# Reordering the work of the next sample inside a cross-attention loop

**Trace summary.** One profiled execution on the slowest core, in us unless ns is written; L12 is line 12 of the kernel. 1 busy time (PEld: TensorE's weight loads), 2 busy tenths in 40 slices (PEclk: granted clock), 3 DMA queues, 4 the chain that ended last, 5 costly groups with the idle time before them and its releaser, 6 DMA issues. The chain is left out here.

```text
span 4189.2 us, 72516 instructions
## 1 busy us (share of the span) xinstructions
PE 3589.1 (86%) x31360; PEld 2387.9 (57%) x31360; DVE 2325.6 (56%) x2671; ACT 1356.0 (32%) x1764; POOL 1396.8 (33%) x892
## 2 busy tenths in 40 slices
PE   6899999997556469999999999999999989565677
PEld 3566666664222245777777878777778645222224
DVE  3566566663299772444444444444444234798972
ACT  1455555554154010222222222222222111444430
POOL 4344444440089110111111111111111001596971
PEclk8899999998789779999999999999999998687999
DMA  6455555541422032111111111111111210221211
GB/s 183 125 138 138 151 139 141 144 122 44 69 68 73 27 118 77 32 44 37 45 38 45 38 45 38 46 38 43 41 40 40 89 58 3 79 81 55 81 48 38
DMA packets 216517, 303.62 MB, mean 72 GB/s; under 512 B 64856, under 2 KB 161688, under 8 KB 214792
## 3 DMA queue, kind: packets, MB, share of 16 engines
q1 hardware_dynamic: 216200, 299.00, 24.6%
HBM read 245.38 MB, written 53.10 MB: 71 GB/s over the span
## 5 line engine op out<-in xcount | busy, mean ns | idle before, releaser
L1336 POOL TENSOR_TENSOR D_ctx_lo<-D_ctx_raw,D_ctx_hi 128x1904 fp32r<-128x1904 f32 x64 | 255.0, 3985 | 1291.0 <-ACT D_ctx_hi L1330 1291.0
L580 DVE TENSOR_REDUCE A_mxc<-A_psX 128x2 f32<-128x768 f32 (+2 forms) x512 | 489.3, 990 | 255.9 <-PE A_psX L610 253.6
L800 ACT ACTIVATE A_probs<-A_psE 128x1024 f32<-128x1024 f32 (+1 forms) x416 | 426.5, 1025 | 316.6 <-PE A_psE L824 310.6
L1354 ACT ACTIVATE D_V<-D_psY 119x384 f32<-119x384 f32 x224 | 110.0, 491 | 842.5 <-PE D_psY L1421 842.5
L1370 DVE TENSOR_REDUCE D_mxc<-D_psE 128x4 f32<-128x1904 f32 (+1 forms) x128 | 242.3, 1893 | 190.6 <-PE D_psE L1440 190.3
L1652 ACT ACTIVATE D_probs<-D_psE 119x2048 f32<-119x2048 f32 x112 | 210.6, 1880 | 420.0 <-PE D_psE L1779 420.0
L234 POOL TENSOR_TENSOR ES_dBx<-E_du,E_Bn 128x512 f32<-128x512 f32 x256 | 317.0, 1270 | 70.7 <-POOLq L49 69.0
L1421 PE MATMUL D_psY<-D_wv_hi,D_ctx_hi 128*119 128x384 f32 (+1 forms) x896 | 314.6, 351 | 16.5 <-DVE D_K_lo L1365 9.0
L1697 DVE TENSOR_TENSOR D_acc<-D_acc,D_probs 119x1024 f32<-119x1024 f32 x96 | 117.7, 1226 | 354.3 <-ACT D_probs L1652 354.3
L1793 PE MATMUL D_psO<-D_probs,D_V 119*32 119x256 f32 (+1 forms) x5376 | 313.3, 381 | 0.0
L1421 PE MATMUL D_psY<-D_wv_hi,D_ctx_lo 128*119 128x384 f32 (+1 forms) x896 | 302.1, 337 | 0.0
(11 more groups left out here) (310 smaller groups left out, 7364.9 us busy)
## 6 DMA issues: line engine op xcount, KB each, us to landing
D_ctx_raw<-in_ctx SPq DMA_DIRECT2D x48, 952.0 KB, 5.2
A_land<-in_ctx SPq DMA_DIRECT2D x32, 768.0 KB, 5.0
A_land<-in_ctx SPq DMA_DIRECT2D x16, 1024.0 KB, 5.5
E_Bn<-bc_scratch SPq DMA_DIRECT2D x64, 256.0 KB, 3.6
E_Cn<-bc_scratch SPq DMA_DIRECT2D x64, 256.0 KB, 3.4
k_scratch<-A_Khl SPq DMA_DIRECT2D x32, 384.0 KB, 5.6
A_Kst<-k_scratch SPq DMA_DIRECT2D x64, 192.0 KB, 3.5
A_land<-in_ctx SPq DMA_DIRECT2D x16, 642.0 KB, 4.4
```

The costliest lines, as they stand in the source:

```text
L580: nc.vector.tensor_reduce(mxc[:, u % 4, :, u // 4], psX[:, x % 2, :, 0:w], axis=AX_X, op=ALU.max).then_inc(x_free, 1)
L800: nc.scalar.activation(probs[0:KW[k], n % NPR, :, :].rearrange("p h q -> p (h q)"), psE[0:KW[k], :], ACT.Exp, scale=HD ** -0.5).then_inc(e ...
L1336: nc.gpsimd.tensor_tensor(ctx_lo[c][:, :, 0:w], ctx_raw[c][:, :, 0:w], ctx_hi[c][:, :, 0:w].bitcast(F32), ALU.subtract).then_inc(lo_done[c ...
```

**Timings so far.**

- time, median of 3: 4190.78 us (4185.1 to 4190.97)
- the profiled execution, its own time: 4190.97 us
- its span in the profile: 4189.2 us
- mean granted TensorE clock: 0.938
- PE busy: 3589.1 us (86%)
- DVE busy: 2325.6 us (56%)
- ACT busy: 1356.0 us (32%)
- POOL busy: 1396.8 us (33%)

**Task.**

```python
def _L1_xattn_ref(latents, context, Wq, Wk, Wv, Wo):
    H, KV, HD = (16, 4, 96)
    G = H // KV
    hidden = jnp.concatenate([context, latents], axis=1)   # 1601 + 64 rows
    q = (latents @ Wq.T).reshape(b, q_len, H, HD)
    k = (hidden @ Wk.T).reshape(b, s_len, KV, HD)
    v = (hidden @ Wv.T).reshape(b, s_len, KV, HD)
    ...
    scores = jnp.einsum('bkgqd,bksd->bkgqs', q, k) * scale
    attn = jax.nn.softmax(scores.astype(jnp.float32), axis=-1).astype(q.dtype)
    out = jnp.einsum('bkgqs,bksd->bkgqd', attn, v)
    ...
    return out @ Wo.T
```

**Modification.** The list `Y`, ScalarE's order, VectorE's order and TensorE's order for the pass over sample j are changed together. On TensorE, `maxima` 0 moves ahead of `weigh(j, 3)` and `maxima` 1 ahead of `values` 0; keys, values and scores of the middle part change places; `maxima` 2 moves ahead of `weigh(j, 6)`; the three `keys` of chunk 2 and of chunk 3 are made in a row, with `maxima` 4 and `maxima` 5 behind them, and `values` 3 follows `maxima` 5. VectorE and ScalarE take their work in the matching order. Every instruction stays, with the same operands.

```diff
--- before.py
+++ after.py
@@ -1244,9 +1244,9 @@
         Y += values_of(j, 12, 13)
         n = j + 1
         if n < B:
-            Y += keys_of(n, 0) + values_of(n, 0) + keys_of(n, 1)[:2] + values_of(n, 1) + keys_of(n, 1)[2:]
-            Y += values_of(n, 2) + keys_of(n, 2) + values_of(n, 3) + keys_of(n, 3) + values_of(n, *range(4, 9))
-            Y += [("R", n)] + values_of(n, 9, 10, 11)
+            Y += keys_of(n, 0) + values_of(n, 0) + keys_of(n, 1)[:1] + values_of(n, 1) + keys_of(n, 1)[1:]
+            Y += values_of(n, 2) + keys_of(n, 2) + keys_of(n, 3) + values_of(n, *range(3, 9)) + [("R", n)]
+            Y += values_of(n, 9, 10, 11)
         else:
             Y += [("P", u) for u in range(NPAIR)]
     nth_y = {key: n for n, key in enumerate(Y)}
@@ -1665,9 +1665,9 @@
                     if nxt < B:
                         value_out(act, nxt, 0)
                     exponentials(j, 4)
-                    exponentials(j, 5)
                     if nxt < B:
                         value_out(act, nxt, 1)
+                    exponentials(j, 5)
                     exponentials(j, 6)
                     if nxt < B:
                         for k in range(2, 11):
@@ -1721,25 +1721,19 @@
                         keys_out(dve, link, nxt, 0, n - 1)
                     read_maxima(dve, nxt, 0)
                     read_maxima(dve, nxt, 1)
-                    keys_out(dve, link, nxt, 1, 0)
-                    add_up(j, 4)
-                    keys_out(dve, link, nxt, 1, 1)
-                    add_up(j, 5)
-                    add_up(j, 6)
-                    keys_out(dve, link, nxt, 1, 2)
+                    for n in range(4, 7):
+                        add_up(j, n)
+                        keys_out(dve, link, nxt, 1, n - 4)
                     read_maxima(dve, nxt, 2)
-                    keys_out(dve, link, nxt, 2, 0)
                     read_maxima(dve, nxt, 3)
                     normalise(j)
-                    keys_out(dve, link, nxt, 2, 1)
-                    keys_out(dve, link, nxt, 2, 2)
+                    for t in range(T):
+                        keys_out(dve, link, nxt, 2, t)
                     read_maxima(dve, nxt, 4)
-                    keys_out(dve, link, nxt, 3, 0)
-                    keys_out(dve, link, nxt, 3, 1)
-                    read_maxima(dve, nxt, 5)
-                    keys_out(dve, link, nxt, 3, 2)
-                    read_maxima(dve, nxt, 6)
-                    read_maxima(dve, nxt, 7)
+                    for t in range(T):
+                        keys_out(dve, link, nxt, 3, t)
+                    for u in range(5, NX):
+                        read_maxima(dve, nxt, u)
                     minus_maxima(dve, link, nxt)
                     rows_out(dve, nxt)
                 for n in range(4):
@@ -1828,40 +1822,33 @@
                         scores(j, n)
                         weigh(j, n - 1)
                         keys(pe, nxt, 0, n - 1)
+                    maxima(pe, nxt, 0)
                     weigh(j, 3)
-                    maxima(pe, nxt, 0)
+                    maxima(pe, nxt, 1)
                     values(pe, nxt, 0)
-                    maxima(pe, nxt, 1)
+                    scores(j, 4)
                     keys(pe, nxt, 1, 0)
-                    scores(j, 4)
-                    keys(pe, nxt, 1, 1)
+                    values(pe, nxt, 1)
                     scores(j, 5)
                     weigh(j, 4)
-                    values(pe, nxt, 1)
+                    keys(pe, nxt, 1, 1)
                     scores(j, 6)
                     weigh(j, 5)
                     keys(pe, nxt, 1, 2)
+                    maxima(pe, nxt, 2)
                     weigh(j, 6)
-                    maxima(pe, nxt, 2)
                     values(pe, nxt, 2)
-                    keys(pe, nxt, 2, 0)
                     maxima(pe, nxt, 3)
                     denominators(j)
-                    keys(pe, nxt, 2, 1)
-                    keys(pe, nxt, 2, 2)
-                    values(pe, nxt, 3)
+                    for t in range(T):
+                        keys(pe, nxt, 2, t)
                     maxima(pe, nxt, 4)
-                    keys(pe, nxt, 3, 0)
-                    keys(pe, nxt, 3, 1)
-                    maxima(pe, nxt, 5)
-                    keys(pe, nxt, 3, 2)
-                    values(pe, nxt, 4)
-                    maxima(pe, nxt, 6)
-                    values(pe, nxt, 5)
-                    values(pe, nxt, 6)
-                    maxima(pe, nxt, 7)
-                    values(pe, nxt, 7)
-                    values(pe, nxt, 8)
+                    for t in range(T):
+                        keys(pe, nxt, 3, t)
+                    for u in range(5, NX):
+                        maxima(pe, nxt, u)
+                        values(pe, nxt, 2 * u - 7)
+                        values(pe, nxt, 2 * u - 6)
                     rows_of_maxima(pe, nxt)
                     for k in range(9, 12):
                         values(pe, nxt, k)
```

**Estimate beforehand.** TensorE was taken to bound the layer-1 attention loop: 6.2 us of new waits less 1.8 removed, net +4.4 us per pass, times 15 is +66 us. Forecast 4256 us, 8 times in 10 between 4230 and 4284.

**Effect.** New time over old: 1.0254, so slower.

| | before | after |
|---|---|---|
| time, median | 4190.88 us | 4299.62 us |
| lowest to highest | 4185.1 to 4205.41 us | 4290.4 to 4313.48 us |
| ratio, 95% interval | | 1.0254 (1.0221 to 1.0288) |
| the profiled execution, its own time | 4190.97 us | 4310.48 us |
| its span | 4189.2 us | 4308.7 us |

A forecast was written before the change was run, and what follows sets the result against it.

The forecast's parts named there:

- the new waits: TensorE, layer-1 attention loop: maxima 0 2.4 us, maxima 2 1.5, maxima 4 1.4, three smaller; together 6.2 us per pass.
- two small ones: TensorE: keys(2,2) waits 0.4 us for the split of keys(2,0); keys(3,2) waits 0.3 us behind read 4 and a split.
- The sixth: TensorE at scores 4 in each pass: a new wait of 0.2 us behind maximum read 1.
- The waits taken away: TensorE in each pass: waits for a key split, ScalarE copies and a maximum read removed, 1.8 us per pass.
- 1.0 us for `values` 3: TensorE at values 3: its wait on a key split is removed, about 1.0 us per pass.
- waits on ScalarE's copies: TensorE: waits of values on ScalarE copies are removed, 0.55 us per pass.
- waits on a maximum read: TensorE: waits of maxima on a read are removed, 0.3 us per pass.
- The other side of the forecast: Loop: buffer hand-over stalls and matmul-kind switches lifted, new waits overlap matmul tails, 4175 us; faster by over 0.2%: chance 0.05.

**Why the prediction was wrong.**

The direction was right, and the time lay outside the range: 4256 us with 4230 to 4284 was forecast, 4299.6 us measured. **The main cause of the measured slowdown is TensorE's waits for VectorE's key splits, 5.54 us per pass and 83.1 us in the 15 passes, and behind the longest of them falls of the granted clock to 0.50, 18.4 us in 11 passes.** Together they are the 101.5 us by which the loop grew.

The prediction had the new waits at the right places; it took away waits that stayed, and it put the clock falls at nothing without a reason. Its sum was +66 us; the waits came to 17 us more and the falls to 18. Either alone would have left the time inside the range; both together did not.

**The new waits: right.** The prediction summed six waits to 6.2 us per pass. Measured from the start of one group of matmuls to the start of the next they are 2.53 (`maxima` 0), 1.60 (`maxima` 2), 1.69 (`maxima` 4: 4.38 less the 2.69 us that such a group of keys takes without a wait) and 0.51 in two small ones, at keys(2,2) and keys(3,2): 6.3 us. The sixth, 0.2 us at `scores` 4, is no addition: the wait for the maximum read that stood at `maxima` 1 has moved there (2.33 us to `scores` 4 after, 2.32 to `maxima` 1 before). The method worked: look at when the producer's last operation ended in the trace of before (split at 2677.32 us), and when the engine would now arrive (2674.95 us). That the addition ahead of this split took 3.26 us and not 1.23 was read from the trace and is in the sum. One reading beside it is wrong, though the sum does not use it: a split was said to end 1.3 to 1.6 us after its matmuls, made up of 0.65 + 0.65 us behind 1.0 us of hand-over, which would be 2.3. In the changed kernel the cast of keys(1,2) starts at 2786.80 us, 0.04 behind the modelled end of its last matmul; the 1.0 us is how long VectorE had stood idle by then.

**The waits taken away: mis-sized, 1.8 us forecast, 0.8 measured** (0.66 for `values` 3 and 0.13 in all other groups). The prediction subtracted 1.0 us for `values` 3, 0.55 for waits on ScalarE's copies and 0.3 for waits on a maximum read. Only the first goes away, and it is worth 0.66: its group of keys took 3.35 us start to start instead of 2.69, while the 1.0 us was the idle time of the weight load, part of which the tail of the matmul before covers. The other two are there after the change as before. The wait on a copy, 0.6 us at most and 11 times in 11 passes, stands at `values` 9, in a part of TensorE's order that the change does not touch. The wait on a read, 0.3 us, only moved from `maxima` 1 to `scores` 4. The prediction never asked at which place they stood. This error is 1.1 us per pass, 17 us in all. With only chunks 2 and 3 in the new order the loop took 24.7 us more, where the prediction's sizes would have given about 4.

**The clock: missed.** The prediction used full-clock durations throughout, since before the change the granted clock was 1.00 in the loop. It treated a wait as costing its own length. In the changed kernel TensorE waits 2.45 us ahead of `maxima` 0, and in 11 of 15 passes the clock then stands at 0.50 (1.2 GHz) for 3.4 us, in which the 48 matmuls of `weigh(j,3)` take 4.48 us and not 2.80. With the head of the pass put back (`weigh(j,3)` ahead of `maxima` 0 and `values` 0 ahead of `maxima` 1 again), so that this wait is gone, each pass was still 3.21 us longer than before, nearly all of it in two waits of 1.5 us, and no pass fell. With only that head changed in the kernel before, a pass without a fall was only 2.34 us longer, with one wait of 2.45 us, and 13 of 15 fell. With the wait cut from 2.45 to 1.53 us by moving one ScalarE cast, one pass in 15 fell, behind the 1.5 us wait of `maxima` 4. This shows that the long single wait brings the falls here; it does not show a threshold between 1.5 and 2.5 us, and the long wait alone does not settle it: it was 2.45 us in the four passes that did not fall too.

**The other side of the forecast**, hidden stalls at buffer hand-overs that the new order would lift so that the kernel would gain, did not show: all groups without one of the named waits came to 90.50 us against 90.63.

**What stays open.** Why 4 of 15 passes with the same wait did not fall is not known. The falls were counted in one profiled execution of each kernel, so how many the others had is not known either. 101.5 of the 108.7 us are placed. The remaining 7 us between the medians are not: in the profiled executions the part ahead of the loop took 1719.4 us after and 1702.1 before, with a mean clock of 0.96 and 1.00 from 360 to 1000 us, in code that is the same. Executions of the kernel before spread over 27 us themselves (4184.76 to 4211.44 in 13 of them), so this is within what one kernel does from one execution to the next, and no run here tells more.

**A layer below: why the addition took 3.26 us.** GpSimd's subtraction of chunk 3 (948 elements per partition) ran at the time: in the kernel before it started at 2672.75 us and took 2.24, VectorE's addition started at 2672.81 and ended at 2676.07, that is 1.08 us behind the end of GpSimd's. In the same pass an addition that had started 0.74 us ahead of another of GpSimd's subtractions (2656.65 against 2657.39 us) kept its 1.22 us. That addition and the two subtractions in the timeline of the kernel before:

```profile
2656.65 1.22 DVE L1698 TENSOR_TENSOR D_acc<-D_acc,D_probs 119x1024 f32<-119x1024 f32 x1
2657.39 4.63 POOL L1336 TENSOR_TENSOR D_ctx_lo<-D_ctx_raw,D_ctx_hi 128x1904 fp32r<-128x1904 f32 x1 [5.11 <-ACT D_ctx_hi L1330]
...
2672.75 2.24 POOL L1336 TENSOR_TENSOR D_ctx_lo<-D_ctx_raw,D_ctx_hi 128x948 fp32r<-128x948 f32 x1 [2.61 <-ACT D_ctx_hi L1330]
```

With the cast that feeds the subtraction moved by one step the same addition takes 1.23 us. In SBUF — State Buffer, section "SBUF: two separate sides", the Trainium skill describes a port pair that VectorE, in an operation with two inputs in SBUF such as this addition, and GpSimd share, and that whoever starts first holds for the whole instruction. These numbers agree: behind the end of the subtraction the addition still took 1.08 us, near its usual 1.23, and the one that came first was not lengthened.

**What to carry to other kernels.**

Where one engine is nearly always busy and the others hand it results, sum its waits at the moment of arrival: take when the producer's last operation ends in the old trace and when the engine would now be there, place by place. A wait counts as removed only if it can be named and the new order covers it; totals of small waits in the old profile are not a credit. And a long single wait on TensorE is to be priced with the half-clock work behind it: here 2.5 us of wait cost 4.2 where the clock fell, so keep a group of matmuls between a producer's matmul and its consumer.

**What was not expected of the hardware.**

A wait of 2.45 us in an engine that is otherwise busy without a break was followed by 3.4 us at a granted clock of 0.50 in 11 and 13 of 15 passes in two kernels, waits of 1.5 us by none in 30 in the kernel with its head put back (`weigh(j,3)` ahead of `maxima` 0), and by one in 45 in the kernel with one ScalarE cast moved. Moving that cast of 1.26 us on ScalarE, an engine busy for a third of the time, made the loop 30.9 us shorter: 0.92 us of wait in each of 15 passes (13.8 us) and ten of the clock falls (17 us).
